# The order of score, projection and value matmuls within a round of attention

**Profile.** How to read it: one execution, slowest core, us unless ns; L and a number is a source line. 1 busy time by engine, 2 the same in 40 slices (tenths; PEclk the granted TensorE clock), 3 DMA queues, 4 the chain that set the end, 5 groups by cost and what they waited for, 6 DMA issues and landing times.

```text
span 2857.8 us, 38592 instructions
## 1 busy us (share of the span) xinstructions
PE 2769.6 (97%) x14394; PEld 2158.6 (76%) x14394; DVE 1623.1 (57%) x2393; ACT 1169.1 (41%) x1858; POOL 910.2 (32%) x763
## 2 busy tenths in 40 slices
PE   8999999999998999999999999999999999999998
PEld 6667676676675788888888888888877777777775
DVE  6766766767666434344443434344665665666666
ACT  4543544544445343434343434344343333333331
POOL 3665666666666211213030302111221221220200
PEclk9999999999998999999999999999999999999999
DMA  5333333233235301010010101031210010010001
GB/s 174 83 89 84 86 86 82 75 102 92 75 89 149 125 0 52 11 41 29 22 51 0 51 0 51 0 118 51 74 45 15 30 45 15 30 45 15 30 30 45
DMA packets 53349, 163.56 MB, mean 57 GB/s; under 512 B 9184, under 2 KB 9696, under 8 KB 43616
## 3 DMA queue, kind: packets, MB, share of 16 engines
q1 hardware_dynamic: 52192, 161.26, 18.5%
q10 hardware_dynamic: 1024, 0.53, 0.1%
HBM read 85.73 MB, written 25.17 MB: 39 GB/s over the span
## 4 chain that ended last, share of the span: by engine, by line
PE 86%; DVE 9%; ACT 2%; issue 1%; DMA 1%; ACTq 1%; SPq 0%; POOL 0%; DVEq 0%
PE bank L831 49%; PE bank L857 12%; PE bank L996 4%; DVE negmax L481 3%; PE bank L613 3%; PE bank L410 3%; PE bank L564 3%; PE bank L474 3%; DVE Of L586 3%; PE bank L395 3%; PE bank L520 2%; PE bank L574 1%; DVE h L355 1%; ACTq L509 1%; ACT PT L533 1%
## 5 line engine op out<-in xcount | busy, mean ns | idle before, releaser
L831 PE MATMUL bank<-h,up 128*128 128x512 f32 x6144 | 1431.5, 391 | 0.3 <-issue 0.3
L831 PEld LDWEIGHTS bank<-h,up 128*128 128x128 f32 x6144 | 1149.9, 188 | 240.9 <-issue 1.0
L533 ACT ACTIVATE PT<-bank 128x512 f32<-128x512 f32 x512 | 298.1, 596 | 323.9 <-PE bank L520 317.3
L481 DVE TENSOR_REDUCE negmax<-bank 128x1 f32<-128x512 f32 x512 | 340.3, 674 | 101.4 <-PE bank L474 99.8
L857 PE MATMUL bank<-hidden,dn 128*128 128x512 f32 x1536 | 367.9, 389 | 0.0
L887 DVE TENSOR_TENSOR prod<-bank,act 128x512 f32<-128x512 f32 x128 | 88.5, 692 | 473.6 <-PE bank L831 473.6
L848 ACT ACTIVATE act<-bank 128x512 f32<-128x512 f32 x256 | 153.2, 598 | 492.6 <-PE bank L831 344.2
L857 PEld LDWEIGHTS bank<-hidden,dn 128*128 128x128 f32 x1536 | 288.1, 188 | 60.3 <-issue 0.4
L318 POOL TENSOR_TENSOR nrm<-nrm 128x4 f32<-128x4 f32 x69 | 20.0, 290 | 900.3 <-DVE nrm L308 896.7
L474 PE MATMUL bank<-QK 96*128 96x512 f32 x512 | 230.8, 451 | 40.3 <-DVE negmax L481 39.3
L520 PEld LDWEIGHTS bank<-QK 98*128 98x128 f32 x1024 | 188.1, 196 | 72.8 <-issue 20.6
(11 more groups left out here) (119 smaller groups left out, 3048.2 us busy)
## 6 DMA issues: line engine op xcount, KB each, us to landing
QK<-stage SPq DMA_DIRECT2D x384, 128.0 KB, 2.3
xr<-x SPq DMA_DIRECT2D x24, 1024.0 KB, 4.9
xn<-x SPq DMA_DIRECT2D x23, 1024.0 KB, 4.9
x<-xr SPq DMA_DIRECT2D x16, 1024.0 KB, 3.9
rawB<-wB SPq DMA_DIRECT2D x16, 768.0 KB, 5.9
rawC<-wC SPq DMA_DIRECT2D x16, 512.0 KB, 3.7
out<-xr SPq DMA_DIRECT2D x7, 1024.0 KB, 3.9
rawD<-wD SPq DMA_DIRECT2D x8, 512.0 KB, 5.7
```

The lines of the kernel that those rows point to most:

```text
L481: dve.reduce_max(negmax[:, c:c + 1], shared_bank(b, ("score", n, j))[:, :], AX.X, negate=True).then_inc(s_nm, 1)
L533: act_.activation(PT[k % 2][:, 2 * half:2 * half + 2, hh], bank[E_BANK[r % 2]][:, :].rearrange("p (t q) -> p t q", t=2), ACT.Exp).then_inc ...
L831: mm = pe.matmul(bank[to][:, :], up[:, p, a, D * half + 128 * kt:D * half + 128 * kt + 128], h[:, par, c, kt], start=(k == 0), stop=(k == 11))
```

**Old kernel.**

- median of 3 runs: 2858.43 us
- profiled execution: 2859.67 us
- its span: 2857.8 us
- TensorE (PE) busy: 2769.6 us, 97%
- VectorE (DVE) busy: 1623.1 us, 57%
- ScalarE (ACT) busy: 1169.1 us, 41%
- GpSimd (POOL) busy: 910.2 us, 32%
- scores, L474: 512 matmuls, 230.8 us busy, 40.3 us idle before them
- maxima, L481: 512 reductions, 340.3 us busy, 101.4 us idle before them
- projections of Q and K, L395: 720 matmuls, 236.7 us busy, none idle before them

**Computes.**

```python
q = split(x @ W_q.T)      # x is the normalised input, (8, 512, 512)
k = split(x @ W_k.T)
v = split(x @ W_v.T)
attn = softmax(scale * einsum('bnqd,bnkd->bnqk', q, k), axis=-1)
o = einsum('bnqk,bnkd->bnqd', attn, v)
x = x + a_alpha * (o.transpose(0, 2, 1, 3).reshape(b, l, dm) @ W_o.T)
```

**Modification.** In every round the score is issued behind the projection matmuls and not ahead of them. In the seventh round (`r == 6`, blocks above 0) it is therefore also behind the key sums and the values of the block before. The other engines keep their order, and the order in which the shared banks are used stays as it was.

```diff
             for k in range(OCT):
                 for r in range(8):
                     shifted(pe, b, k, r)
-                    n, j = score_of(k, r)
-                    if n < OCT or not last:
-                        scores(pe, b, n, j)
                     if r == 6 and k > 0:
                         key_sums(pe, b, k - 1)
                         values(pe, b, k - 1)
                     if k < 4 or not last:
                         i = 8 * (k % 2) + r
                         project_pair(pe, jobs, b, k // 2, sum(PROJECT[:i]), sum(PROJECT[:i + 1]))
+                    n, j = score_of(k, r)
+                    if n < OCT or not last:
+                        scores(pe, b, n, j)
                     if r == 4 and (k + 1 < OCT or not last):
                         rows(pe, b, k + 1)
```

**After the run.** Run time stayed within half a per cent, up by 0.15%.

The kernel takes 2863.78 us after the change, against 2859.72 us before, medians of 20 runs each. The ratio is 1.0015, with a 95% interval of 1.0008 to 1.0022: about 4 us slower. The single runs lie between 2859.35 and 2870.08 us, before between 2857.21 and 2861.15 us.

The account below looks back on a forecast made before the run. At most 46 us of TensorE waits was removable. Per tile, two odd blocks at 0.5 to 0.8 us plus three even at 0.2, less 0.4, made about 1.3 us; seven tiles 9 us: 2867 us, range 2857 to 2878.

Parts of the forecast that it names:

- slower by over 0.2%: Whole kernel: the outcome given most weight, chance 0.62.
- the band below: Whole kernel: time within 0.2% of the kernel before, chance 0.24.
- The mechanism of it: Odd blocks, seventh round: late maximum, split and next maximum end 0.8 us later; about 0.5 us reaches TensorE.
- The 0.5 us: Odd blocks: part of the 0.8 us delay reaching TensorE, with maxima ending at 464.46 and transposes following at 464.98.
- the 46 us of recorded waits on VectorE: TensorE, 100 to 1250 us: 37.9 us ahead of scores, 8.1 us ahead of transposes; all the change can remove.
- The term that was mis-sized: Even blocks: the moved maximum fills most of VectorE's 2.27 us hole and delays the chain by 0.2 us, three per tile.
- The gift of the projections: Six rounds of a block: projections ahead of a score's wait give back at most 0.4 us, about once per tile.
- The other side: Projections cover waits VectorE's queue does not renew, 2 us per tile; late maximum fits idle time; 2846 us; faster 0.14.

**Why the prediction was right, and where it was not.**

The time lies in the range and on the forecast side: 2863.78 us, where 2867 us and slower were forecast. The chance was laid on slower by over 0.2%, though, and the measured 0.15%, with an interval from 0.08 to 0.22%, rather falls in the band below. The forecast difference of 9 us was over twice the measured one of 4 us.

**The main cause.** The change is slower because the score of the seventh round in the odd blocks now stands behind 2.3 us of key sums and values. With that one order put back in odd blocks, and everything else of the change kept, the kernel took 2856.99 us, ratio 0.9989 (0.9980 to 0.9998) to the kernel before, against 1.0015 (1.0008 to 1.0022) for the whole change. The move of the seventh round's score alone, without any other part of the change, gave 1.0048 (1.0034 to 1.0061), some 14 us. A lower clock is not the reason: the granted clock was 1.00 before and after in the parts of a tile that grew in odd blocks.

By the time from one block's key sums to the next block's, that move alone added 1.90 us to each tile: 1.12 us behind blocks 1 and 5, 0.34 us behind the even blocks, 0.43 us in the stretch around the fifth block, where the granted clock was lower as well (0.77 to 0.79, against 0.79 to 0.89 before), and next to nothing at the end of the tile.

**The mechanism of it was foreseen.** The prediction said that in odd blocks VectorE would have the seventh round's maximum, the split of the stage and the eighth round's maximum in a row behind the values. It said that the last of them would be 0.8 us late and 0.5 to 0.8 us of that would reach TensorE. In the traces of two kernels that both have the projections moved, that maximum ended 3.76 us behind the start of the key sums with the seventh round as before and 4.72 us with it changed. Of this 0.96 us, 0.24 us is the score that no longer stands between the exponents and the key sums, so the chain is 0.7 us late. Take blocks 1 and 5 of a tile, counted from 0, the odd ones that aren't followed by the wait for the next tile's input. The stretches from the key sums issued there to the next ones grew by 0.49 and 0.74 us (9.99 to 10.48, 9.83 to 10.57) when the seventh round was changed on top of the rest. The second pair holds one tile apart from the rest in each kernel (11.07 and 10.28 us); without it, it reads 9.76 and 10.48.

One step on the way was not sound. The 0.5 us was drawn from the transposes of the maxima, which started 0.52 us behind the last maximum (464.46 to 464.98 us); by that room only 0.3 us of the 0.8 us would have got through. With the seventh round alone changed, the room was still there: the last of the three maxima ended at 471.45 us and the transposes started at 471.98. The delay had reached TensorE before them, at the scores, each of which waits for the maximum two places back: six scores in a row took 5.77 us from first to last start, and not 5.04 us. So the size was right and the path to it another. The prediction also took the 46 us of recorded waits on VectorE as all that the change could remove; their total is no measure of the time lost. These waits came to 43.9 us with the seventh round alone changed, 2.1 us less, and the kernel took 14 us more.

**The term that was mis-sized is that of the even blocks.** The prediction added two odd blocks at 0.5 to 0.8 us, three even ones at 0.2 us, and took off 0.4 us for the projections. That makes 1.2 to 1.8 us per tile, of which it used 1.3 us. Measured were 0.61 us. The odd blocks gave 1.23 us with the rest of the change made, as forecast. The even blocks were to give 0.6 us, because the transposes of the maxima already waited there. Their stretches, from key sums to key sums, grew by 0.08 to 0.09 us each. But they grow by 0.05 to 0.07 us with the projections moved alone, so the late score adds 0.01 to 0.03 us to each, 0.05 us in all. Without the moved projections it is not free, 0.11 to 0.12 us each or 0.34 us per tile, still little over half of what was forecast. VectorE had been idle for 2.27 us there, and the moved maximum takes its time from that hole.

**One stretch was left out of the sum.** From the key sums issued in block 3 of a tile to those in block 4 the kernel became 0.37 us shorter per tile, 2.6 us in seven tiles, while the rest of the tile grew by 0.98 us, 6.9 us in seven. This is the one part in which the granted clock fell well below 1.00: 0.79 to 0.89 before, and after the change 0.77 to 0.79 in four tiles but 1.00 in three. Those three took 13.96 to 13.97 us, the other four 14.94 to 15.65 us, and before it was 15.11 us in the mean. How much of the 0.37 us is the clock and how much the order of work was not separated.

**The gift of the projections had the right size, by another route.** The prediction counted 0.4 us once per tile, because VectorE's queue sets the end of the wait. With only the projections moved, the tile became 0.43 us shorter, 3.0 us in seven tiles, and 3.6 us between the medians. Where the queue was full the prediction's reason held: in even blocks the score's wait of 0.20 us went, the transposes waited 0.79 us and not 0.32 us, and the stretch grew. The stretches behind blocks 1 and 5 became 0.24 and 0.27 us shorter. There the queue had room: ahead of the transposes were 0.52 us in one such block before, and 0.15 us in one with the projections moved. The scores waited 0.40 and 0.19 us per tile before, and 0.20 and 0.00 us then.

Beside the late maximum the projections look worth more: the change of the seventh round costs 0.48% alone, and only 0.27% on top of the moved projections (0.9988 to 1.0015). So they give back some 9 us of its cost (1.0048 to 1.0015), not 3.6 us. By stretches nearly all of the surplus lies in the one with the falling clock (0.80 us per tile against 0.10 us); elsewhere the projections give 0.49 us per tile beside the late maximum and 0.33 us alone. Whether the surplus is more than the clock's chance stays open.

**A wait was overlooked, and it was no loss.** The prediction did not see that in the fifth block the projections of the next tile wait for VectorE's split of its normalised input. With the projections ahead of the score, TensorE stopped for that 13.4 us in total. It looks like the reason for the slowdown and isn't. With the projections moved and the seventh round as before, TensorE stopped for the same cause for 11.4 us, and the kernel was faster than before (2855.83 us). And with the old order restored in the four rounds concerned, the wait vanished, the scores waited 28.6 us and not 13.0 us, and the kernel was not faster (2866.44 us, ratio 1.0026, 1.0017 to 1.0035). VectorE's queue sets the end of both waits.

**The other side** that the prediction named was 2846 us, with gifts of some 2 us per tile. The gifts alone were 0.43 us per tile, and the late maximum did not fit into VectorE's idle time in odd blocks.

**The spread of the runs** grew from 4 to 11 us. The mean granted clock of the 20 runs after the change goes with it: 0.987 to 0.989 in the five fastest, 0.982 to 0.984 in the four slowest. In the block in which the next tile's input is awaited the clock falls in some tiles and not in others. In windows of two tiles after the change (window, length, TensorE busy, granted clock, DMA share, GB/s):

```profile
205.80:221.50 15.70, 13.33 (x82) 0.79 0.44 102
434.00:447.90 13.90, 10.93 (x78) 1.00 0.50 112
```

Both tiles had waits of 0.59, 1.2 and 0.2 us at the same places. The first then went on at the lower granted clock, and took 15.65 us and not 13.97. In the kernel before, none of these stretches of the first seven tiles kept the full clock throughout (0.79 in the first tile, 0.88 or 0.89 in the others), and they differ less (14.25 us once, 15.96 us in the first tile, about 15.1 us in five). One of them, in the kernel before:

```profile
430.60:445.60 15.00, 11.50 (x79) 0.89 0.47 107
```

That these falls make the spread of the whole time is an inference from these profiles and from the clocks of the 20 runs; it wasn't tested.

**What to carry to other kernels.**

Where two engines hand short tasks to each other through two banks, look at what the other engine does during the longest block of work of the first. A task handed over just ahead of that block can be done for free; behind it, it comes together with all that queues there. Filling a wait with independent work helps only where the queue that ends the wait has room of its own, so count the next wait on the same queue too. And before a difference in one stretch is put down to the order of work, compare the granted clock there. A new wait of 13 us in the profile need not cost anything: put the order back for that place alone before blaming it.

**What the runs showed of the hardware.**

VectorE's splits of the normalised input (L355, two inputs in SBUF) take 0.62 to 0.68 us, but much longer when they start in the midst of an addition on GpSimd. In the fifth block before the change:

```profile
437.16 2.36 POOL L550 TENSOR_TENSOR acc<-acc,PT 128x1024 f32<-128x1024 f32 x1
437.64 2.43 DVE L355 TENSOR_TENSOR h<-xn,h 128x512 fp32r<-128x512 f32 x1
```

After the change two of them are hit in each tile:

```profile
434.78 2.60 POOL L543 TENSOR_TENSOR acc<-PT 128x1024 f32<-128x1024 f32 x1 [2.05 <-PE bank L574]
435.05 2.88 DVE L355 TENSOR_TENSOR h<-xn,h 128x512 fp32r<-128x512 f32 x1
...
437.78 2.39 POOL L548 TENSOR_TENSOR acc<-acc,PT 128x1024 f32<-128x1024 f32 x1 [0.40 <-ACT PT L533]
...
439.05 1.67 DVE L355 TENSOR_TENSOR h<-xn,h 128x512 fp32r<-128x512 f32 x1
```

In all three cases the split ends 0.55 us behind GpSimd's addition (439.52 to 440.07, 437.38 to 437.93, 440.17 to 440.72), though it had started 0.27 to 1.27 us behind the addition's start. Where the two started within 0.02 us of each other, GpSimd was the one held up in six of seven tiles of the kernel before, with 2.92 us in place of some 2.4 us, and the split kept its time:

```profile
434.16 2.92 POOL L548 TENSOR_TENSOR acc<-acc,PT 128x1024 f32<-128x1024 f32 x1
434.18 0.68 DVE L355 TENSOR_TENSOR h<-xn,h 128x512 fp32r<-128x512 f32 x1
```

In the one other tile it was the other way round: the addition took 2.36 us and the split 2.89 us.

The maxima, which read a bank, keep their 0.62 to 0.69 us. The Trainium skill, page "SBUF — State Buffer", section "Who interferes with whom", says that a VectorE instruction with two SBUF inputs contends with a GpSimd instruction that reads SBUF, that the lock is exclusive, and that a reduction never contends; these rows agree. The longest regular wait of a score before the change, 2.59 us, was for the maximum that stood behind such a split in VectorE's queue and started at 439.99 us.

TensorE's granted clock fell in the midst of work that went on. After the change, in the tile with the slow stretch (same columns as the windows above):

```profile
212.60:214.60 2.00, 1.71 (x6) 1.00 0.90 208
214.60:216.10 1.50, 1.19 (x4) 0.56 0.87 198
216.10:218.10 2.00, 2.00 (x6) 0.50 0.90 205
```

0.50 is 1.2 GHz, 1.00 is 2.4 GHz. The longest wait ahead of the fall was 1.22 us. All seven tiles had the same first two waits (0.59 and 1.21 to 1.23 us), and in three of them the clock stayed at 1.00. The Trainium skill, page "TensorE: Matmul & The Clock Gate", section "HAM oscillation — how this bites in real kernels", describes a clock that falls at waits and makes the next burst start slow; the trace agrees as far as the fall and the slower matmuls go. The waits in that section's example are longer than the longest here.
